# Gated delta stage: heads in dense products between zeros, and the turned state summed in PSUM

## The edit

- Gram and read become products of 128 x 128: the four heads' keys (k_apart) and states (ST) stand on the diagonal between zeros, and one product serves the four heads of a batch.
- One step takes all eight batches, so a chunk has one step in place of two.
- The state's increment is made turned, from the rows of K, and summed in a PSUM bank (ps_st) over all chunks; ScalarE copies it to the diagonal blocks of ST in four instructions, one a head. The add and the turn of S on VectorE are gone.
- Output and state are separate products. Output and read share one PSUM bank; the next read waits for the copy of the output.
- Gram runs three groups ahead, in the last two chunks of a group; lower and tinv have three buffers. k_apart has one buffer and comes in four loads a group, in runs of 32 elements.
- The columns of the inverse are spread over the four chunks (4, 5, 4, 3 pairs). Three groups pass through gram, and the first inverse is made, before the first step.

```diff
-        k_in = [sb(f"k_in{i}", [P, NCH, CH]) for i in range(2)]
+        HB = BATCH
+        k_apart = sb("k_apart", [P, NCH, HEADS, CH])
         kq_in = [sb(f"kq_in{i}", [P, 2, NCH, CH]) for i in range(4)]
...
+        ST = sb("ST", [P, HB, HEADS, HD])
+        rT, r, mid = (sb(name, [P, HB, HD]) for name in ("rT", "r", "mid"))
         ps_g = [ps(f"dl_g{i}", [P, 8, 2, CH]) for i in range(2)]
-        ps_s = [ps(f"dl_s{h}", [P, HB, 128]) for h in range(2)]
-        ps_m = [ps(f"dl_m{h}", [P, HB, CH]) for h in range(2)]
+        ps_s = ps("dl_s", [P, HB, 2, CH])
+        ps_m, ps_st, ps_idle = (ps(f"dl_{name}", [P, 2 * HB, HD]) for name in ("m", "st", "idle"))
...
-        HALF = 11
+        HALF = 15
         SOLVE = 2 * (CH - 1)
 
 
-
-        ALONE_AT = {1: 3, 2: 1, 5: 3, 6: 1, 7: 1}
-        TAKE_AT = {1: 0, 3: 1, 5: 2, 7: 3}
-        PAIRS_AT = {9: 4, 10: 1, 11: 1, 13: 4, 14: 1}
-        LAST_AT = {k: (3, 1, 1)[k % 4 - 1] for k in range(16) if k % 4}
-
-
-        GRAM_PLACES = {0: (0,), 1: (1,), 2: (2,), 3: (3,)}
+        GRAM_AT = {2: (0, 1), 3: (2, 3)}
+        COLUMNS_AT = (4, 5, 4, 3)
...
                 def load_k(g):
-                    if g >= 2:
-                        sp.wait_ge(grammed, QUARTERS * (g - 1))
-                    sp.dma_start(k_in[g % 2][:, :, :].rearrange(whole), kept["k"][g, :, :])\
-                      .then_inc(k_loaded[g % 2], 16)
+                    if g >= 1:
+                        sp.wait_ge(grammed, QUARTERS * g)
+                    else:
+                        sp.wait_ge(zeroed, 2)
+                    for h, rows in enumerate(heads()):
+                        sp.dma_start(k_apart[rows, :, h, :], kept["k"][g, rows, :].rearrange("p (n t) -> p n t", t=CH))\
+                          .then_inc(k_loaded, 16)
+
...
+                load_kq(0)
                 load_k(0)
+                load_kr(0)
+                load_v(0)
+                load_kq(1)
+                load_kr(1)
                 load_k(1)
-                load_v(0)
+                load_kq(2)
+                load_kr(2)
                 load_k(2)
+                load_k(3)
                 for g in range(GROUPS):
                     if g + 1 < GROUPS:
                         load_v(g + 1)
                     if g + 3 < GROUPS:
-                        load_k(g + 3)
+                        load_kq(g + 3)
+                        load_kr(g + 3)
+                    if g + 4 < GROUPS:
+                        load_k(g + 4)
...
+                        if at >= 2:
+                            wait_before_product(pe, passed, gram_taken, at - 1)
                         for i in range(8):
-                            for rows in heads():
-                                mm = pe.matmul(ps_g[quarter % 2][rows, i, :, :], k_in[g % 2][rows, 8 * quarter + i, :],
-                                               kq_in[g % 4][rows, :, 8 * quarter + i, :], start=True, stop=True)
+                            n = 8 * quarter + i
+                            mm = pe.matmul(ps_g[quarter % 2][:, i, :, :],
+                                           k_apart[:, n, :, :].rearrange("p h t -> p (h t)"), kq_in[g % 4][:, :, n, :],
+                                           start=True, stop=True)
                         mm.then_inc(grammed, 1)
...
+                def read(g, c):
+                    for b in range(HB):
+                        mm = pe.matmul(ps_s[:, b, :, :], ST[:, b, :, :].rearrange("p h d -> p (h d)"),
+                                       kq_in[g % 4][:, :, b * CG + c, :], start=b == 0, stop=False,
+                                       skip_group_check=True)
+                    mm.then_inc(read_s, 1)
 
+                    attention, rows_k, inverse = ak[g % 4][:, 0, :, :], ak[g % 4][:, 1, :, :], tt[g % 2]
                     for c in range(CG):
-                        at = [g * STEPS + 2 * c + h for h in range(2)]
-                        for h in range(2):
...
+                        at = g * STEPS + c
+                        if at == 0:
+                            pe.wait_ge(zeroed, 2)
+                        else:
+                            pe.wait_ge(st_ready, HEADS * at)
+                            wait_before_product(pe, passed, o_copied, at)
+                        read(g, c)
+                        stay_awake(2)
                         if c == 0:
                             pe.wait_ge(t_ready, g + 1)
-                        for h in range(2):
-                            wait_before_product(pe, passed, r_ready, at[h] + 1)
-                            for b in range(HB):
-                                n = (HB * h + b) * CG + c
-                                for rows in heads():
-                                    mm = pe.matmul(ps_m[h][rows, b, :], tt[g % 2][rows, n, :], r[h][rows, b, :],
-                                                   start=True, stop=True)
-                            mm.then_inc(mid_done, 1)
+                            pe.wait_ge(kr_loaded[g % 2], 16 * (g // 2 + 1))
+                        wait_before_product(pe, passed, r_ready, at + 1)
+                        for b in range(HB):
+                            for rows in heads():
+                                mm = pe.matmul(ps_m[rows, b, :], inverse[rows, b * CG + c, :], r[rows, b, :],
+                                               start=True, stop=True)
+                        mm.then_inc(mid_done, 1)
+                        stay_awake(1)
+                        if g + 3 < GROUPS and c in GRAM_AT:
+                            gram(g + 3, GRAM_AT[c])
+                        wait_before_product(pe, passed, mid_ready, at + 1)
+                        for b in range(HB):
+                            for rows in heads():
+                                mm = pe.matmul(ps_st[rows, b, :], rows_k[rows, b * CG + c, :], mid[rows, b, :],
+                                               start=at == 0 and b == 0, stop=b == HB - 1, skip_group_check=True)
+                        mm.then_inc(st_done, 1)
+                        for b in range(HB):
+                            for rows in heads():
+                                mm = pe.matmul(ps_s[rows, b, 1, :], mid[rows, b, :], attention[rows, b * CG + c, :],
+                                               start=False, stop=b == HB - 1, skip_group_check=True)
+                        mm.then_inc(out_done, 1)
                         stay_awake(2)
-                        for h in range(2):
-                            wait_before_product(pe, passed, mid_ready, at[h] + 1)
-                            for b in range(HB):
-                                n = (HB * h + b) * CG + c
-                                for rows in heads():
-                                    mm = pe.matmul(ps_s[h][rows, b, 32:96], mid[h][rows, b, :], ak[g % 4][rows, :, n, :],
-                                                   start=False, stop=(b == HB - 1), skip_group_check=True)
-                            mm.then_inc(out_done, 1)
-                        while_waiting(2 * c + 1)
...
                     for c in range(CG):
-                        at = [g * STEPS + 2 * c + h for h in range(2)]
-                        if g + 2 < GROUPS and 2 * c in GRAM_PLACES:
-                            copy_gram(g + 2, GRAM_PLACES[2 * c])
-                        for h in range(2):
-                            act.wait_ge(mid_done, at[h] + 1)
-                            if not (g == 0 and c == 0):
-                                act.wait_ge(out_done, at[h] - 1)
-                            act.activation(mid[h][:, :, :], ps_m[h][:, :, :], ACT.Copy).then_inc(mid_ready, 1)
-                        for h in range(2):
-                            act.wait_ge(s_added, at[h] + 1)
-                            chunks = o_buf[g % 2][:, :, :].rearrange("p (b c) t -> p b c t", c=CG)
-                            act.activation(chunks[:, HB * h:HB * h + HB, c, :], ps_s[h][:, :, 32:64], ACT.Copy)\
-                               .then_inc(o_copied, 1)
-                        if g + 2 < GROUPS and 2 * c + 1 in GRAM_PLACES:
-                            copy_gram(g + 2, GRAM_PLACES[2 * c + 1])
+                        at = g * STEPS + c
+                        act.wait_ge(mid_done, at + 1)
+                        if at > 0:
+                            act.wait_ge(out_done, at)
+                        act.activation(mid[:, :, :], ps_m[:, 0:HB, :], ACT.Copy).then_inc(mid_ready, 1)
+                        if g + 3 < GROUPS and c in GRAM_AT:
+                            copy_gram(g + 3, GRAM_AT[c])
+                        act.wait_ge(st_done, at + 1)
+                        for h, rows in enumerate(heads()):
+                            act.activation(ST[rows, :, h, :], ps_st[rows, 0:HB, :], ACT.Copy).then_inc(st_ready, 1)
+                        act.wait_ge(out_done, at + 1)
+                        chunks = o_buf[g % 2][:, :, :].rearrange("p (b c) t -> p b c t", c=CG)
```

(182 more changed lines are left out.)

32 lines of the change are left out of this document (7 added, 25 removed).

## What the kernel has to compute

```python
def step(S, ch):
    Q, K, V, bt = ch
    Kb = K * bt
    Vb = V * bt
    A = jnp.eye(C, dtype=dt) + jnp.tril(jnp.einsum('bhcd,bhed->bhce', Kb, K), -1)
    T = solve_triangular(A.astype(jnp.float32), jnp.broadcast_to(I32, A.shape), lower=True).astype(dt)
    W = T @ Kb
    U = T @ Vb
    St = S.swapaxes(-1, -2)
    mid = U - W @ St
    O = Q @ St + jnp.einsum('bhcd,bhed->bhce', Q, K) * M @ mid
    S_new = S + mid.swapaxes(-1, -2) @ K
    return (S_new, O)
```

## The kernel as it stood

| quantity | before |
|---|---|
| profiled execution | 1551.13 us |
| span of the profile | 1549.1 us |
| TensorE busy | 1319.9 us, 85% |
| VectorE busy | 1302.1 us, 84% |
| ScalarE busy | 890.2 us, 57% |
| GpSimd busy | 183.1 us, 12% |
| mean granted clock of TensorE | 0.934 |
| delta stage: first load issued | 973.6 us |
| inverse of the first group turned | 1027.4 us |
| inverse of the last group turned | 1278.1 us |

### Its profile

One profiled execution on the slowest core, in us unless ns is written; L12 is line 12 of the kernel. 1 busy time (PEld: TensorE's weight loads), 2 busy tenths in 40 slices (PEclk: granted clock), 3 DMA queues, 4 the chain that ended last, 5 costly groups with the idle time before them and its releaser, 6 DMA issues. The chain is left out here.

```text
span 1549.1 us, 37784 instructions
## 1 busy us (share of the span) xinstructions
PE 1319.9 (85%) x13575; PEld 997.3 (64%) x13575; DVE 1302.1 (84%) x2872; ACT 890.2 (57%) x1651; POOL 183.1 (12%) x114
## 2 busy tenths in 40 slices
PE   4899979999999999999969997437777776788887
PEld 3676656777777777777758886424454444566666
DVE  7776469999999999999969997288777882999996
ACT  3664258777777777777858885111111211666674
POOL 3340001100000000000032222000000000221121
PEclk9899999999999999999979999569878999899998
DMA  9000024334444444444405555602222001011110
GB/s 243 4 1 2 8 68 119 120 117 122 122 119 122 119 122 120 120 119 115 125 24 145 155 154 156 252 23 85 85 85 85 31 31 64 28 62 61 61 61 21
DMA packets 122266, 142.31 MB, mean 92 GB/s; under 512 B 8768, under 2 KB 78752, under 8 KB 121120
## 3 DMA queue, kind: packets, MB, share of 16 engines
q1 hardware_dynamic: 118720, 135.50, 29.7%
q10 hardware_dynamic: 3424, 5.10, 0.9%
HBM read 106.49 MB, written 34.08 MB: 91 GB/s over the span
## 5 line engine op out<-in xcount | busy, mean ns | idle before, releaser
L1225 ACT ACTIVATE glu_a<-moe_a,b1s 128x512 f32<-128x512 f32 x256 | 176.7, 690 | 120.2 <-DVE a_lo L1302 66.9
L1278 DVE TENSOR_TENSOR glu_a<-glu_a,gate_row 128x512 f32<-128x512 f32 x256 | 176.0, 688 | 0.0
L1123 PE MATMUL moe_a<-x_hi,w_hi 128*128 128x512 f32 x256 | 129.3, 505 | 5.2 <-DVE w_lo L1287 5.2
L1302 DVE TENSOR_TENSOR a_lo<-glu_a,a_hi 128x512 fp32r<-128x512 f32 x192 | 131.9, 687 | 0.7 <-PE moe_y L1153 0.7
L1201 ACT ACTIVATE a_hi<-glu_a 128x512 fp32r<-128x512 f32 x192 | 120.6, 628 | 2.2 <-DVE glu_a L1278 2.0
L1270 DVE SCALAR_TENSOR_TENSOR glu_a<-glu_a,keyT 128x512 f32<-128x512 f32 x128 | 101.0, 789 | 0.1
L1125 PE MATMUL moe_a<-x_hi,w_lo 128*128 128x512 f32 x256 | 100.7, 393 | 0.0
L1124 PE MATMUL moe_a<-x_lo,w_hi 128*128 128x512 f32 x256 | 100.6, 393 | 0.0
L1125 PE MATMUL moe_b<-x_hi,w_lo 128*128 128x512 f32 x256 | 100.2, 391 | 0.0
L1124 PE MATMUL moe_b<-x_lo,w_hi 128*128 128x512 f32 x256 | 100.2, 391 | 0.0
L1123 PE MATMUL moe_b<-x_hi,w_hi 128*128 128x512 f32 x256 | 100.1, 391 | 0.0
(11 more groups left out here) (282 smaller groups left out, 3437.7 us busy)
## 6 DMA issues: line engine op xcount, KB each, us to landing
gate_row<-gate_scratch SPq DMA_DIRECT2D x256, 256.0 KB, 3.3
kq_in<-kq_scratch SPq DMA_DIRECT2D x8, 1024.0 KB, 7.6
acc<-in_L_attn_inputs SPq DMA_DIRECT2D x8, 512.0 KB, 7.0
kq_scratch<-q_out SPq DMA_DIRECT2D x16, 256.0 KB, 2.3
xq_scratch<-qT SPq DMA_DIRECT2D x16, 256.0 KB, 2.1
v_scratch<-v_out SPq DMA_DIRECT2D x16, 256.0 KB, 2.4
k_scratch<-k_out SPq DMA_DIRECT2D x16, 256.0 KB, 2.8
k_rows_scratch<-k_rows SPq DMA_DIRECT2D x16, 256.0 KB, 3.2
```

The lines of the kernel that those rows point to most:

```text
L1123: pe.matmul(bank[:, :], w1_hi[:, e, s, :], hi, start=True, stop=False)
L1225: act.activation(glu_a[e % 4][:, :], ps_a[u][:, :], ACT.Gelu_apprx_sigmoid, bias=w["b1"][:, 0, e:e + 1]).then_inc(a_glu, 1)
L1278: dve.tensor_tensor(a, a, gate_row[e % 4][:, :], ALU.mult).then_inc(weighted, 1)
L1302: dve.tensor_tensor(a_lo[i % 2][:, :], glu_a[e % 4][:, :], a_hi[i % 3][:, :], ALU.subtract)\
```

## A guess before measuring

VectorE was to bound full chunks, a chunk's chain those with gram and the last group. Five groups save 2.3 us each, two 5.3 (22 us); last group loses 5, start 7: gain about 10, so 1540 us, range 1510 to 1570.

## On the chip

Slower: a run takes 8.4% more time than it did.

The changed kernel takes 1683.26 us (median of four runs, 1669.22 to 1699.13) against 1548.89 us: 1.084 times as long, 95% interval 1.074 to 1.093. The profiled execution took 1669.22 us, the fastest of the four.

What follows compares the result with a forecast made beforehand.

Steps and rivals of the forecast that it cites:

- VectorE bounds the full chunks: Delta stage: VectorE bounds chunks full of columns; a chunk's chain bounds those with gram and the last group.
- taking the add and the turn of the state away: Delta stage, VectorE: both removed, 0.31 + 0.28 us for each half, saving 4.7 us a group.
- 1.6 us for the dense read: Read in a chunk's new chain: 1.6 us, since eight products need sixteen dense weight loads.
- sixteen loads of 0.125 us: Dense read on TensorE: eight products need sixteen weight loads, each taking 0.125 us.
- chain of 7.3 us: One chunk's new chain, from read through residue, mid, state and copies to waits between engines: 7.3 us.
- 1.5 us for gram in a chunk: Gram in two chunks of a group adds about 1.5 us each; a group with gram costs about 33.5 us.
- the start at 7 us: Start of the delta stage: loses 7 us through clearing, three groups passing through gram, and four more columns.
- the clearing: Start of the delta stage: clearing k_apart takes four times 0.95 us.
- four columns: Start of the delta stage: four more columns stand before the first step, part of the 7 us lost.
- the lost overlap of the halves: Each chunk: one step of eight batches loses the halves' overlap; before, two full chunks took 12.0 us together.
- The four copies and the wait for the copied output: Chunk chain: four copies of ST, one after another, 1.4 us; output copy 0.4 us; waits between engines 0.7 us.
- The way to the slower side that the prediction named: Dense gram and read at low-clock load rate, ST copies bare: 9.5 us a chunk, 1578 us; slower had chance 0.28.

## Afterwards

### Why the prediction was wrong

A gain of about 10 us was predicted; the kernel lost 134.4 us. The main cause of the measured outcome is the dense read, in which K and Q meet the states of four heads that stand between zeros. With the read put back to 32 x 32 products, and nothing else, the kernel fell from 1683.26 to 1615.83 us, half of the loss. Per chunk the dense read, 16 instructions with 128 columns of weights and 64 columns to move, takes 1.97 us at 2.4 GHz and 3.65 us at 1.2 GHz; the small one takes 1.10 and 1.93 us, though it has 64 instructions. The weight loads fill it: 1.86 of the 1.97 us. The Trainium skill, "TensorE: Matmul & The Clock Gate", section "LDWEIGHTS (loading the stationary operand)", states that a weight load takes its number of columns divided by 1.2, in nanoseconds, whatever its rows; 107 ns for 128 columns is an estimate from it. Here a dense instruction in an unbroken stretch took 115 ns at 2.4 GHz (3.68 us for 32), which comes near, and 217 ns at 1.2 GHz, which does not. The number of columns alone does not explain why the small read is cheaper, for 64 loads of 32 columns are as many as 16 of 128. What the traces show is how closely the loads follow each other: the small ones last 101 ns or more each, and yet 64 of them end within 0.96 us, one every 15 ns, side by side; the dense ones last 186 ns or more and come every 116 ns.

The read's own saving comes from the width and not from the clock: over all chunks the dense read took 3.08 us and, put back, the small one 1.65 us on average (52.8 us over 32), and both means lie two thirds of the way from their upper to their lower level. These 45.7 us are most of the 50.4 us by which the two profiled executions differ. The clock came back too, from 0.63 to 0.80 in the seven groups, and the other fp32 products behind the first turn took 26.7 us less, but TensorE's pauses grew by 20 us in the same stretch.

- The prediction said that VectorE bounds the full chunks and that taking the add and the turn of the state away frees it. VectorE's work did fall, from 200.4 to 156.2 us in the seven groups, but it bought nothing: already before it was busy for only 28.6 of the 35.8 us of a group, and after it stood idle for 158.6 us of the stage until the chain of a chunk had ended with the read.
- It took 1.6 us for the dense read, by a weight load in the last pass, where the granted clock was 1.00 (1345 to 1358 us). Its own figures, sixteen loads of 0.125 us, give 2.0 us, and at 2.4 GHz it is 1.97 us; on average it was 3.08 us (98.5 us over 32 chunks). This term came out nearly twice as large, and over the 32 chunks that makes 47 us.
- It took the clock for granted: all terms were read at 2.4 GHz, and the seven groups ran at 0.63. Its chain of 7.3 us is near what a chunk took at 2.4 GHz without a pause (7.45 us); at 1.2 GHz a chunk of the last group took 11.31 us, 10.05 us without its pause of 1.26 us. With idle products between the dense ones the clock rose to 0.75 and the kernel took 1707.26 us, so this way of raising it costs more than it gives; what the low clock costs by itself no run took apart.
- It left out TensorE's pauses, of up to 5 us, to which the traces give no releaser (here: over 0.9 us between two neighbouring weight loads, with no wait between them). The change did not add to them: from the first turn of the inverse to the end of the stage there were 29 before, 44 us in all, and 22 after, 40 us. But a chain read without them is too short: the 7.45 us were 9.15 with one. The traces do show where they stand. Counted along TensorE's instructions, weight loads included, all of them, in the kernel before, the changed one and all six variants, fall on one and the same place in every 256 instructions, within two: on 22 of the 56 such places in this part of the changed kernel, on 28 of 68 with the read small (60 us), on 46 of 75 with gram small too (90 us). A form with more instructions passes more of these places, a price that the prediction did not have. Why TensorE pauses there stays open.
- It added 1.5 us for gram in a chunk. Two quarters took 3.7 us at 2.4 GHz and 6.9 us at 1.2 GHz. Yet with gram alone put back to small products the seven groups were no shorter (333.4 us against 324.2), so this is not where the groups lost.
- It priced the start at 7 us, by the clearing and four columns; it cost 23. The clearing was sized well (3.51 us). The dense grams at 1.2 GHz were not seen: with small gram the first inverse was turned at 1035.9 us in place of 1051.7. That start was 8.4 us longer than before, close to the 7 us.
- It charged one step a chunk for the lost overlap of the halves. The kernel before with one step for all batches took 1550.89 us, 0.3% more than the kernel before in the same runs: that term was close to nothing.
- The four copies and the wait for the copied output were seen and are a small part: with one copy and a second PSUM bank, on top of the small read, the kernel took 1602.29 us, 9 to 14 us less.
- The way to the slower side that the prediction named, dense products at the low clock with the copies bare, was the right mechanism; its 9.5 us a chunk was 11.6 us (324.2 us over 28 chunks). Its 1578 us charge the last group as if a chunk took 7.3 us there; with 9.5 us throughout its own terms give some 1587 us.

What stays open is the rest, some 51 us between the kernel with the read small, one copy and a second bank (1602.29 us) and the kernel before with one step for all batches (1550.89 us). About 15 us of it are the dense gram in the start, by the traces. In the last group the former takes 7.8 to 8.9 us a chunk with a pause of 1.5 to 1.8 us in each, the latter 5.9 to 6.2 us where no pause falls. Output and state as separate products make 256 small instructions a chunk in place of 192, and the pauses behind the first turn sum to 62 us in the former and 40 us in the latter. That the longer instruction stream makes this difference fits the places of the pauses, but no run tried it.

### What to carry to other kernels

Before four small products are packed into one with zeros around, compare the time of both forms in a trace: for these fp32 products with 64 columns, sixteen instructions of 128 x 128, zeros included, took nearly twice as long as sixty-four of 32 x 32, whose weight loads ran side by side. A term that is read at one clock must be priced at the other as well when the change alters what TensorE does between its waits. Relieving the busiest engine pays only if the chain through the others does not grow by more. Where an engine pauses at fixed places of its instruction stream, the number of instructions is a term of its own.

### What had not been expected of the hardware

- TensorE was busy for all of 13.89 us with dense fp32 products of 64 columns, twice in the start, and the granted clock stayed at 0.50, which is 1.2 GHz:

```profile
985.93:999.82 13.89, 13.89 (x64) 13.70 (x64) 1.27 (x3) 1.81 (x3) 0.00 (x0) 0.50 0.37 151
1006.00:1019.89 13.89, 13.88 (x64) 13.69 (x64) 2.33 (x7) 1.82 (x3) 0.00 (x0) 0.50 0.23 92
```

The Trainium skill, "TensorE: Matmul & The Clock Gate", Part 1, section "What's actually happening", has the clock follow how busy TensorE is; the trace shows a stretch without a gap at the lower level, so a busy share alone does not tell the clock. TensorE had stood idle for 25.09 and 6.18 us ahead of the two. In the groups, between other products, the same dense gram also ran at 1.00 (3.68 us from 1179.09 us).

- TensorE's pauses without a releaser stand at one place in every 256 of its instructions, in all eight traces, though not at each such place. From the first turn to the end of the stage the changed kernel ran 14366 TensorE instructions, 56 times 256, and an instruction queue moved 56 packets (packets, MB, share of the DMA engines):

```profile
q8 instruction: 56, 0.92, 1.0%
```

- A copy of 32 x 256 on ScalarE took 375 ns on average, one of 128 x 256 384 ns: four copies by head cost four times one copy of all heads.

```profile
L1893 ACT ACTIVATE ST<-dl_st 32x256 f32<-32x256 f32 x128 | 48.0, 375 | 50.6 <-PE dl_st L1843 47.9
L1896 ACT ACTIVATE o_buf<-dl_s 128x256 f32<-128x256 f32 x32 | 12.3, 384 | 10.9 <-PE dl_s L1848 10.2
```
